# Projection units of a 64-wide attention, handed between three engines in halves of eight heads

## The edit

The signals `proj`, `roped` and `passed` count halves instead of units. TensorE signals each projected bank, VectorE starts on a bank when it is projected, ScalarE signals each passed half, and TensorE transposes a half when that half is added and passed. The one addition over 16 heads becomes two over 8. The first of them is issued after the cosine product of the second half and ahead of its two sine products; the second one after all products. The products, the passes, the transposes and the copies are the same in number and size.

```diff
--- before.py
+++ after.py
@@ -1020,8 +1020,8 @@
                 if i >= 4:
                     wait_value(i - 4)
                 else:
-                    pe.wait_ge(roped, nu - 1 + i // 2)
-                    pe.wait_ge(passed, nu - 1 + i // 2)
+                    pe.wait_ge(roped, 2 * (nu - 2) + i + 1)
+                    pe.wait_ge(passed, 2 * (nu - 2) + i + 1)
                 pe.matmul(c.ps[4 + i % 4][:, :], kv[:, t * P:(t + 1) * P], wv[:, m:m + TOK], start=True,
                           stop=True).then_inc(valued, 1)
 
@@ -1091,9 +1091,9 @@
                     mm.then_inc(done, 1)
 
             def unit_turned(k):
-                pe.wait_ge(roped, k + 1)
-                pe.wait_ge(passed, k + 1)
                 for m in range(2):
+                    pe.wait_ge(roped, 2 * k + m + 1)
+                    pe.wait_ge(passed, 2 * k + m + 1)
                     if k >= 1:
                         pe.wait_ge(tfree, 2 * k + m - 1)
                     for f in range(4):
@@ -1102,13 +1102,12 @@
                     mm.then_inc(tr, 1)
 
             for i, (j, t) in enumerate(units):
-                if i >= 2:
-                    pe.wait_ge(roped, i - 1)
-                    pe.wait_ge(passed, i - 1)
                 for m in range(2):
-                    mm = pe.matmul(unit_bank(i, m)[:, :], (kv if j else c.xT)[:, t * P:(t + 1) * P],
-                                   (wk if j else wq)[:, m * 512:(m + 1) * 512], start=True, stop=True)
-                mm.then_inc(proj, 1)
+                    if i >= 2:
+                        pe.wait_ge(roped, 2 * (i - 2) + m + 1)
+                        pe.wait_ge(passed, 2 * (i - 2) + m + 1)
+                    pe.matmul(unit_bank(i, m)[:, :], (kv if j else c.xT)[:, t * P:(t + 1) * P],
+                              (wk if j else wq)[:, m * 512:(m + 1) * 512], start=True, stop=True).then_inc(proj, 1)
                 if i:
                     unit_turned(i - 1)
 
@@ -1165,17 +1164,21 @@
             v = Chain(dve, rchain)
             half = ROT // 2
             for i, (j, t) in enumerate(units):
-                dve.wait_ge(proj, i + 1)
-                if i >= 2:
-                    dve.wait_ge(tr, 2 * i - 2)
-                if i >= 1:
-                    dve.wait_ge(roped, i)
                 cos = c.rope[:, t % QT, j, 0:ROT]
                 sin = c.rope[:, t % QT, j, ROT:2 * ROT]
 
                 def over_heads(a):
                     return a.rearrange("p (h d) -> p h d", h=1).to_broadcast([P, HEADS // 2, a.shape[-1]])
+                def add(m):
+                    dve.wait_ge(v.sem, 6 * i + 3 * (m + 1))
+                    full = c.roped[:, i % 2, m * 512:(m + 1) * 512].rearrange("p (h d) -> p h d", d=DH)[:, :, 0:ROT]
+                    dve.tensor_tensor(full, full, c.rot[:, m * 8:(m + 1) * 8, :], ALU.add).then_inc(roped, 1)
                 for m in range(2):
+                    dve.wait_ge(proj, 2 * i + m + 1)
+                    if i >= 2:
+                        dve.wait_ge(tr, 2 * i - 3 + m)
+                    if i >= 1:
+                        dve.wait_ge(roped, 2 * (i - 1) + m + 1)
                     src = unit_bank(i, m)[:, :].rearrange("p (h d) -> p h d", d=DH)
                     dst = c.roped[:, i % 2, m * 512:(m + 1) * 512].rearrange("p (h d) -> p h d", d=DH)
                     tmp = c.rot[:, m * 8:(m + 1) * 8, :]
@@ -1187,9 +1190,9 @@
                         else:
                             v.mark(dve.scalar_tensor_tensor(out=out, in0=a, scalar=c.rstd[:, t:t + 1], in1=over_heads(table),
                                                             op0=ALU.mult, op1=ALU.mult))
-                dve.wait_ge(v.sem, v.n)
-                full = c.roped[:, i % 2, :].rearrange("p (h d) -> p h d", d=DH)[:, :, 0:ROT]
-                dve.tensor_tensor(full, full, c.rot[:, :, :], ALU.add).then_inc(roped, 1)
+                        if m == 1 and out.shape[-1] == ROT:
+                            add(0)
+                add(1)
 
             for i in range(n + 1):
                 if i < n:
@@ -1250,16 +1253,15 @@
                     act.copy((c.kT if j else c.qT)[:, 4 * m:4 * m + 4, t * P:(t + 1) * P],
                              c.ps[m][:, :].rearrange("p (f n) -> p f n", f=4)).then_inc(tfree, 1)
             for i, (j, t) in enumerate(units):
-                act.wait_ge(proj, i + 1)
-                if i >= 2:
-                    act.wait_ge(tr, 2 * i - 2)
                 for m in range(2):
+                    act.wait_ge(proj, 2 * i + m + 1)
+                    if i >= 2:
+                        act.wait_ge(tr, 2 * i - 3 + m)
                     act.wait_ge(rchain, 6 * i + 3 * (m + 1))
-                    cp = act.activation(c.roped[:, i % 2, m * 512:(m + 1) * 512]
+                    act.activation(c.roped[:, i % 2, m * 512:(m + 1) * 512]
                                         .rearrange("p (h d) -> p h d", d=DH)[:, :, ROT:DH],
                                         unit_bank(i, m)[:, :].rearrange("p (h d) -> p h d", d=DH)[:, :, ROT:DH],
-                                        ACT.Copy, scale=scale_of(j, t))
-                cp.then_inc(passed, 1)
+                                        ACT.Copy, scale=scale_of(j, t)).then_inc(passed, 1)
                 if i:
                     unit_out(i - 1)
             unit_out(nu - 1)
```

## The computation

```python
def apply_rope(t, freqs):
    rd = freqs.shape[-1]                       # 32
    t1, tp = (t[..., :rd], t[..., rd:])
    half = rd // 2
    a, b = (t1[..., :half], t1[..., half:])
    rot = jnp.concatenate([-b, a], axis=-1)
    t1 = t1 * jnp.cos(freqs) + rot * jnp.sin(freqs)
    return jnp.concatenate([t1, tp], axis=-1)

def attention(x, ctx, Wq, Wk, Wv, Wo, bo, pe_q, pe_k, mask):   # NH, DH = 16, 64
    q = (x @ Wq).reshape(b, n, NH, DH).transpose(0, 2, 1, 3) * DH ** (-0.5)
    k = (ctx @ Wk).reshape(b, m, NH, DH).transpose(0, 2, 1, 3)
    v = (ctx @ Wv).reshape(b, m, NH, DH).transpose(0, 2, 1, 3)
    q = apply_rope(q, pe_q)
    k = apply_rope(k, pe_k)
    sim = jnp.einsum('bhid,bhjd->bhij', q, k)
    ...
    attn = jax.nn.softmax(sim, axis=-1)
    out = jnp.einsum('bhij,bhjd->bhid', attn, v)
    out = out.transpose(0, 2, 1, 3).reshape(b, n, NH * DH)
    return out @ Wo + bo
```

## The kernel as it stood

| | before |
|---|---|
| median of 3 executions | 1410.75 us (1408.65 to 1411.94) |
| profiled execution: time / span | 1410.23 / 1408.2 us |
| TensorE busy | 1234.3 us, 88% of the span |
| VectorE busy | 903.5 us, 64% |
| ScalarE busy | 703.2 us, 50% |
| GpSimd busy | 289.0 us, 21% |
| mean granted TensorE clock | 0.955 |

### Profiler output for the unedited kernel

One profiled execution on the slowest core, in us unless ns is written; L12 is line 12 of the kernel. 1 busy time (PEld: TensorE's weight loads), 2 busy tenths in 40 slices (PEclk: granted clock), 3 DMA queues, 4 the chain that ended last, 5 costly groups with the idle time before them and its releaser, 6 DMA issues. The chain is left out here.

```text
span 1408.2 us, 24452 instructions
## 1 busy us (share of the span) xinstructions
PE 1234.3 (88%) x8471; PEld 809.4 (57%) x8487; DVE 903.5 (64%) x2814; ACT 703.2 (50%) x1947; POOL 289.0 (21%) x590
## 2 busy tenths in 40 slices
PE   1888989999899899786888989999899999787895
PEld 1456646657557567443455746657657567444484
DVE  3655677676576775564664677677576775565631
ACT  0552357476377474253452357477377474353322
POOL 1000005135035052000000005225025053000245
PEclk9998999999999999898798999999999999899998
DMA  5400000100200000121400000100200000121143
GB/s 138 137 1 1 0 1 2 60 1 2 77 1 1 1 1 2 36 78 33 138 2 1 1 1 1 61 1 1 78 1 1 1 1 2 39 73 31 62 112 29
DMA packets 45948, 42.68 MB, mean 30 GB/s; under 512 B 3977, under 2 KB 37951, under 8 KB 45820
## 3 DMA queue, kind: packets, MB, share of 16 engines
q1 hardware_dynamic: 36092, 35.38, 8.0%
q0 software_dynamic: 3280, 2.44, 1.2%
q10 hardware_dynamic: 6448, 3.24, 0.9%
HBM read 38.08 MB, written 3.96 MB: 30 GB/s over the span
## 5 line engine op out<-in xcount | busy, mean ns | idle before, releaser
L1229 POOL TENSOR_SCALAR probsT<-probsT,pair_inv 128x256 f32<-128x256 f32 x256 | 117.7, 482 | 851.3 <-DVE pair_inv L1154 851.3
L1198 DVE TENSOR_REDUCE pair_neg_max<-bank 128x2 f32<-128x512 f32 x256 | 160.2, 683 | 41.9 <-PE bank L1042 41.8
L1160 DVE COPY probsT<-bank 128x512 f32<-128x512 f32 x192 | 127.6, 678 | 57.8 <-PE bank L1062 57.8
L1274 ACT ACTIVATE probsT<-bank,pair_neg_max 128x256 f32<-128x256 f32 x256 | 117.7, 485 | 36.5 <-DVE pair_neg_max L1198 36.5
L1274 ACT ACTIVATE roped<-bank,pair_neg_max 128x256 f32<-128x256 f32 x256 | 117.7, 485 | 36.5 <-DVE pair_neg_max L1198 36.5
L1229 POOL TENSOR_SCALAR roped<-roped,pair_inv 128x256 f32<-128x256 f32 x256 | 117.5, 483 | 79.6 <-DVE pair_inv L1154 79.6
L1042 PE MATMUL bank<-kT,qT 64*128 64x256 f32 x1024 | 130.7, 383 | 0.0
L1077 PE MATMUL bank<-probsT,v_tok 128*64 128x256 f32 x1024 | 124.6, 385 | 0.0
L1042 PEld LDWEIGHTS bank<-kT,qT 64*128 64x128 f32 x1024 | 95.5, 187 | 23.2 <-issue 7.1
L1109 PE MATMUL bank<-w_attn,xT 128*128 128x512 f32 x192 | 93.6, 615 | 11.0 <-PEq L1510 4.2
L934 DVE TENSOR_REDUCE neg_max_heads<-bank 128x2 f32<-128x512 f32 x128 | 79.5, 683 | 35.0 <-PE bank L858 34.5
(11 more groups left out here) (351 smaller groups left out, 2279.4 us busy)
## 6 DMA issues: line engine op xcount, KB each, us to landing
w_attn<-in_L_ffn_rg SPq DMA_DIRECT2D x9, 256.0 KB, 6.1
w_attn<-in_L_ffn_ru SPq DMA_DIRECT2D x9, 256.0 KB, 6.1
w_attn<-in_L_ffn_rd SPq DMA_DIRECT2D x9, 256.0 KB, 6.5
w_attn<-in_L_xattn_Wq SPq DMA_DIRECT2D x4, 512.0 KB, 3.9
w_attn<-in_L_xattn_Wk SPq DMA_DIRECT2D x4, 512.0 KB, 4.8
w_attn<-in_L_xattn_Wv SPq DMA_DIRECT2D x4, 512.0 KB, 6.0
w_attn<-in_L_xattn_Wo SPq DMA_DIRECT2D x4, 512.0 KB, 7.3
w_attn<-in_L_xattn_cWq SPq DMA_DIRECT2D x4, 512.0 KB, 5.8
```

The source lines that it names most:

```text
L1160: dve.tensor_copy(c.probsT[:, s, :], turn_bank(4 * k + s)[:, :]).then_inc(copied, 1)
L1198: dve.tensor_reduce(c.pair_nmx[:, i % 2, s, :], scores[s][:, :].rearrange("p (t k) -> p t k", t=QT), AX.X, ALU.max, negate=True).then_inc( ...
L1229: done = pool.tensor_scalar(p, p, c.pair_inv[:, k % 2, s, t:t + 1], 1.0, ALU.mult, ALU.mult)
L1274: ex = act.activation(probs(i, s)[:, t, :], scores[s][:, t * S:(t + 1) * S], ACT.Exp, bias=c.pair_nmx[:, i % 2, s, t:t + 1], accum_out=c.p ...
```

## Forecast, written ahead of the run

The prediction took a three-engine loop (5.87 us per two units) as the bound, then TensorE at 5.58; steady units, phase starts and ends summed to 17 us, cut to 14 for attention and VectorE's work: 1397 us, range 1391 to 1404.

## Timing with the edit

Run time went down by 0.74%.

The changed kernel takes 1399.03 us (median of 4, 1396.24 to 1400.76) against 1410.16 us (median of 4, 1408.65 to 1411.94): ratio 0.9926, 95% interval 0.9906 to 0.9946, so 11.1 us faster. The profiled execution took 1399.83 us, with a span of 1398.1 us.

A forecast was written before the change was run, and what follows sets the result against it.

The forecast's parts named there:

- a loop through three engines: In the eight projection phases, projection, VectorE, ScalarE's copy and TensorE's transposes set 5.87 us per two units, falling to 5.28.
- The steady units: Six steady units of each projection phase: 0.14 us gained per unit, about 0.9 us a phase.
- a deduction of 3 us: Taken off the sum of 17 us, leaving 14, because the attention behind the phases may take some of the gain.
- The price of the early addition: Half addition ahead of the last product holds back ScalarE's second pass and copies by about 0.35 us, an estimate.
- TensorE as the next bound: In steady units the loop falls to 5.28 us per two units, below TensorE's 5.58, so TensorE sets the pace.
- The start of a phase: TensorE's 1.01 us idle ahead of the first transposes goes: 1.0 gained per masked phase, 0.5 per context phase.
- The end of a phase: At the end of each projection phase the last unit's turn comes about 0.5 us earlier.
- The attention behind may take some of the gain: Attention following the projection phases may give back part of the gain, so 14 us was taken instead of 17.
- the sum of 17: Total over four masked and four context phases: 4 x (0.9 + 1.0 + 0.5) + 4 x (0.9 + 0.5 + 0.5) us.
- The way to 1421 us: Added waits and split addition make VectorE the bound at 3.1 us a unit, costing 11 us; chance of slower 0.06.
- The prediction's 2.63 for VectorE's work: VectorE has about 2.63 us of work per unit in the projection phases, little under TensorE's 2.79.

## Review

### Why the prediction was right in size, and where it was wrong

The prediction was 1397 us, range 1391 to 1404, for a gain of 14 us; the changed kernel took 1399.03 us, 11.1 us less than before. The way of the gain was right: a loop through three engines, which the half projection signal shortens and the early half addition lengthens. That the number came so close is in part luck. The steady units gave 8.8 us where 7.2 were predicted, the starts and ends of the phases 2.4 where 10 were predicted, and a deduction of 3 us that no measurement stood behind took back part of the excess.

**The main cause.** In the changed kernel VectorE starts rotating a unit when its first bank is projected. With this one signal halved and everything else as before, the kernel took 1398.5 us against 1410.98 on the same chip, 12.5 us faster (95% interval of the ratio 0.9877 to 0.9938): the whole gain. Before the change two units took 5.86 us, in a loop: VectorE's start to TensorE's turn 3.04, turn to projection 0.90, projection to VectorE's start 1.92. In the changed kernel the last part is 1.07, and the loop 5.47. The loop and not the engines' own work was the bound: moving one ScalarE copy ahead of one pass in the kernel before brought it to 1402.2 us, 8.8 us faster, with the same operations on every engine.

**The price of the early addition: foreseen in kind.** The prediction said that a half addition ahead of the last two products holds back ScalarE's second pass and its copies by about 0.35. It is 0.42: 3.46 from VectorE's start to the turn where it was 3.04. But the prediction took this as hidden behind TensorE, and it was not. With the first addition behind all products the kernel took 1390.8 us, 8 to 9 us below the changed one. Halves added and turned early, without the half projection signal, took 1422.99 us, 12.0 us slower than before.

**TensorE as the next bound, at 2.79 us a unit: wrong.** The prediction said that the loop would fall below TensorE's own work, which would then set the pace. The change did not reach TensorE's pace, and that pace is lower. The prediction added durations, 0.91 and 1.88. But the 1.88 of four matmul records runs to the end of the last one, and the next instruction starts earlier: in the changed kernel a projection starts at 392.48 and the next turn at 394.20, 1.72 later. TensorE's own unit is 0.87 + 1.72 = 2.59, and two units take 5.19 in the context phases of the kernel with the half projection signal alone and in all phases of the one with the first addition behind all products. The changed kernel stays at 5.47, held by the loop. The prediction had made that loop 5.28: it took 0.94 off, where 0.85 came (1.92 to 1.07), added 0.35, where 0.42 came, and left out the transposes' 0.05 (0.90 to 0.95). So the loop was put 0.19 too low and TensorE's pace, taken as the bound, 0.39 too high, and the forecast of 5.58 for two units missed the measured 5.47 by only 0.11. Predicted for the steady units of the eight phases were 8 x 0.9 = 7.2 us; the five steps from the second turn to the seventh gave 4 x 0.90 in masked and 4 x 1.29 in context phases, 8.8. The Trainium skill, "TensorE: Matmul & The Clock Gate", in "Step-by-step: what each phase is for", says that the drain of one matmul overlaps the filling of the next; by that rule a run of matmuls is costed from start to start, and the trace agrees: records of 0.59 us start 0.43 us apart (1.72 for four).

**The start of a phase: 6 us predicted, 1.4 measured.** TensorE's idle time of 1.01 ahead of the first transposes did go, but 0.52 came back between their two halves, and the second unit's turn waits for ScalarE's copy. In the context phases that turn comes 7.31 us after the start of the phase and came 7.33 before; in a masked phase with the clock granted in full, 7.78 and 7.78. The prediction had read the masked start from the phase at 373.60 us, where the granted clock was 0.50, which is 1.2 of 2.4 GHz: VectorE waited 1.86 there, and 0.17 in the phase at 1010 us. The 1.4 us come almost wholly from the four masked starts (-0.5, +1.2, +0.7, 0.0), and in the first three of them the two traces were granted different clocks, so they belong to the clock as much as to the change: 9.46 at 0.50 became 8.31 at 0.59, but there the first 0.6 us had still run at 1.00. What the half signal saves at equal low clocks no run shows.

**The end of a phase: 4 us predicted, 1.0 measured.** The time from the seventh turn to the first value projection went from 3.96 to 3.75 in masked phases and from 3.25 to 3.22 in context phases. The last turn still waits for ScalarE's copy or stands behind a score product.

**"The attention behind may take some of the gain": it took none.** The gains of the eight phases add up to 11.1 us, as much as the medians differ, and behind the value projections of a masked phase both kernels take the same 66.15 us. The deduction of 3 us made for it happened to cover half of the 6 us by which the sum of 17 was too high.

**The way to 1421 us, VectorE as the bound through added waits: did not happen.** VectorE's own unit with two half additions fits in the 2.59 us that the kernel with both additions last reaches. The prediction's 2.63 for VectorE's work is about the time from a unit's first product to the end of its addition (391.75 to 394.39 in the kernel before); from start to start, with one whole addition and the half projection signal, a masked unit took 2.73. The kernel with halved additions and turns and the projection signalled once a unit did take 1422.99 us, but by the loop: VectorE waited up to 1.31 us a unit for projections there.

### What to carry to other kernels

When engines hand tiles round in a ring, write the loop as start-to-start times read from the timeline and compare it with each engine's own start-to-start pace; in these kernels the larger one was the time, and the sum of durations was neither. A split into halves pays first at the hand-over that lies in the loop (here the projection signal), and an operation moved forward to serve a half is paid by whoever waits for the operations behind it: change one hand-over at a time and put the extra operations last. Read every repeated stage at all its instances before one of them stands for the others, with the granted clock beside it.

### What the runs showed that was not expected

- Two half additions next to each other cost VectorE less than one whole one. In masked phases a unit takes 2.59 us with two (381.59 to 384.18) and 2.73 with one, from start to start. The additions begin earlier, 0.52 after the start of the last pair of products (275.34 to 275.86) against 0.64 (384.88 to 385.52), because the first half addition waits only for the products of the first bank. And the next unit's first product follows at most 0.71 after the start of the additions (275.86 to 276.57) against 0.78 (385.52 to 386.30), because that product waits only for the first half addition. Both causes are read from the program's waits and were not tested alone.
- Gains of parts of one loop do not add: the half projection signal alone gave -12.5 us, the half additions and turns without it +12.0 us, both together -11.1 us. With the half signal alone the loop would be about 5.0 us for two units (an estimate, 3.04 + 0.90 + 1.07), less than TensorE's 5.19 or VectorE's 5.46 allow; some of the room it leaves is what the early addition uses up.
- The same masked phase starts at different granted clocks in the traces before and after (1.00 and 0.60 for the first one, 0.66 and 1.00 for the third). Its first stretch spreads over 1.7 us in the kernel before (7.77 to 9.46) and over 0.5 in the changed one (7.78 to 8.31), but the changed kernel's trace has no start that ran at 0.50 from its first product on.
